# Four graph layers on one core: the order table of every engine rewritten on a grid of 512 places a step instead of 64

## The diff under test

The grid has 512 places a step. The table has new numbers for all operations (an old place times 8 would be the same order), and new waits stand where an operation's inputs were guaranteed by the old order alone. The two waits at the head of PE's step 2 go to the operations that need them. Operations, tiles, buffers and transfers stay; the rotation of the three side banks follows the new order.

```diff
 P = 128
-SLOTS = 64
+SLOTS = 512
 XS = 16.0
 WS = 1024.0
 ES = 1024.0
@@ -38,32 +24,37 @@
 
 
 
-UNIT = range(0, SLOTS, 2)
-SETUP_SLOTS = [2, 8, 16, 22, 28, 34, 40, 46, 52]
+UNIT = range(0, SLOTS, 16)
+SETUP_SLOTS = [16, 64, 128, 176, 224, 272, 320, 368, 416]
 WHEN = {
-    "sync": {"load_xt": [2], "pack": [26, 69], "load_xr": [92], "store": [250]},
-    "gpsimd": {"scale_xt": [15], "split_xt": [19], "split_qk": [30, 32, 36, 39], "shift_xr": [102],
-               "split_x1": [165], "add_bias1": [166], "split_x3": [224], "add_bias3": [229],
-               "rsqrt": [164, 184, 216, 234]},
-    "scalar": {"exp_scores": [68 + u for u in UNIT], "evict_pt": [72 + u for u in UNIT], "xt_high": [20],
-               "qk_high": [26, 33, 41, 48], "v_evict": [80, 82], "r_evict": [104, 143], "o_high": [108, 153],
-               "x_high1": [168], "ax_high1": [173, 177], "xT_high1": [170, 171], "xT_high2": [193, 193],
-               "xT_high3": [228, 234], "exp_gat": [208, 208, 210, 210], "wh_high": [202, 204],
-               "eT_high": [210, 210, 212, 215], "x_high3": [226], "ax_high3": [234, 234]},
-    "vector": {"row_max": [64 + u for u in UNIT], "evict_qk": [24, 31, 39, 44], "sum_inverse": [99, 133],
-               "normalise": [104, 149], "o_low": [111, 153], "add_y0": [156, 160], "mean_var0": [164],
-               "apply0": [166, 166], "xT_low1": [170, 172], "ax_low1": [172, 177], "add_mi1": [177, 180],
-               "add_mj1": [180, 185], "mean_var1": [185], "apply1": [189, 189], "xT_low2": [192, 193],
-               "neighbour_max": [201, 201, 201, 201], "logit_max": [201], "logits": [205, 205, 209, 209],
-               "wh_low": [204, 206], "eT_low": [210, 210, 210, 215], "add_yo": [216, 219], "mean_var2": [220],
-               "apply2": [224, 224], "xT_low3": [229, 234], "ax_low3": [234, 234], "add_mi3": [234, 234],
-               "add_mj3": [234, 234], "mean_var3": [244], "apply3": [254, 254]},
-    "tensor": {"scores": [64 + u for u in UNIT], "transpose_p": [72 + u for u in UNIT],
-               "times_v": [88, 100, 105, 106, 125, 126, 145, 145], "q": [24, 36], "k": [28, 44], "v": [81, 82],
-               "r": [102, 142], "y0": [156, 161], "t1": [170, 170], "ax1": [172, 177], "mi1": [177, 180],
-               "mj1": [181, 185], "t2": [193, 193], "db": [196], "s": [202], "wh": [202, 204],
-               "ta": [210, 210, 212, 215], "yo": [215, 218], "t3": [228, 234], "ax3": [234, 234], "mi3": [234, 234],
-               "mj3": [234, 234]},
+    "sync": {"load_xt": [492], "pack": [989, 1219], "load_xr": [1254], "store": [2757]},
+    "gpsimd": {"scale_xt": [91], "split_xt": [136], "split_qk": [297, 317, 378, 505], "shift_xr": [1062], "split_x1":
+               [1320], "add_bias1": [1323], "split_x3": [1690], "add_bias3": [1753], "rsqrt": [1233, 1370, 1689,
+               1876]},
+    "scalar": {"exp_scores": [584, 600, 616, 632, 648, 664, 680, 696, 712, 728, 745, 760, 776, 792, 808, 824, 840,
+               856, 872, 888, 904, 920, 936, 952, 968, 984, 1000, 1016, 1032, 1048, 1064, 1080], "evict_pt": [638 + u
+               for u in UNIT], "xt_high": [239], "qk_high": [377, 433, 458, 580], "v_evict": [703, 746], "r_evict":
+               [987, 1174], "o_high": [1035, 1237], "x_high1": [1369], "ax_high1": [1420, 1423], "xT_high1": [1398,
+               1437], "xT_high2": [1561, 1572], "xT_high3": [1824, 1846], "exp_gat": [1687, 1698, 1722, 1731],
+               "wh_high": [1641, 1674], "eT_high": [1709, 1728, 1729, 1768], "x_high3": [1818], "ax_high3": [1861,
+               1868]},
+    "vector": {"row_max": [512, 528, 544, 560, 576, 592, 608, 624, 640, 656, 672, 688, 704, 722, 736, 752, 768, 784,
+               800, 816, 832, 848, 864, 880, 896, 912, 928, 944, 960, 976, 992, 1008], "evict_qk": [258, 310, 405,
+               485], "sum_inverse": [855, 1057], "normalise": [980, 1197], "o_low": [1035, 1233], "add_y0": [1243,
+               1265], "mean_var0": [1292], "apply0": [1318, 1319], "xT_low1": [1368, 1399], "ax_low1": [1394, 1398],
+               "add_mi1": [1442, 1451], "add_mj1": [1450, 1477], "mean_var1": [1482], "apply1": [1497, 1498],
+               "xT_low2": [1540, 1546], "neighbour_max": [1574, 1575, 1599, 1612], "logit_max": [1620], "logits":
+               [1623, 1641, 1668, 1697], "wh_low": [1621, 1662], "eT_low": [1692, 1703, 1707, 1721], "add_yo": [1720,
+               1747], "mean_var2": [1751], "apply2": [1771, 1774], "xT_low3": [1823, 1826], "ax_low3": [1836, 1857],
+               "add_mi3": [1861, 1877], "add_mj3": [1876, 1918], "mean_var3": [1959], "apply3": [2228, 2256]},
+    "tensor": {"scores": [512, 528, 544, 560, 576, 592, 608, 624, 640, 656, 672, 688, 704, 720, 736, 752, 768, 784,
+               801, 816, 832, 848, 864, 880, 897, 912, 928, 944, 960, 976, 992, 1008], "transpose_p": [604, 620, 636,
+               652, 668, 684, 700, 716, 732, 748, 764, 780, 796, 812, 828, 844, 861, 876, 892, 908, 924, 940, 956,
+               973, 988, 1004, 1020, 1036, 1052, 1068, 1084, 1100], "times_v": [756, 800, 977, 978, 1041, 1114, 1141,
+               1167], "q": [260, 405], "k": [324, 495], "v": [669, 715], "r": [972, 1133], "y0": [1250, 1270], "t1":
+               [1372, 1408], "ax1": [1401, 1403], "mi1": [1432, 1467], "mj1": [1450, 1474], "t2": [1526, 1538], "db":
+               [1572], "s": [1574], "wh": [1603, 1634], "ta": [1691, 1699, 1722, 1738], "yo": [1733, 1757], "t3":
+               [1798, 1811], "ax3": [1839, 1862], "mi3": [1866, 1873], "mj3": [1871, 1922]},
 }
 SIDE_STAGES = ["q", "k", "v", "r", "y0", "t1", "ax1", "mi1", "mj1", "t2", "db", "s", "wh", "ta", "yo", "t3", "ax3",
                "mi3", "mj3"]
@@ -85,8 +76,8 @@
     NC = D // P
     UNITS = H * NT
     GROUP = 8
-    LAST = 3
-    assert (NT, NC, DH, 2 * UNITS) == (4, 2, 32, SLOTS)
+    LAST = max(s for slots in WHEN.values() for name in slots.values() for s in name) // SLOTS
+    assert (NT, NC, DH, 16 * UNITS) == (4, 2, 32, SLOTS)
     SCORE = 1.0 / DH ** 0.5 / (XS * XS)
     HALF = N // 2
     RING = 4
@@ -780,6 +771,7 @@
 
             def logits(b, t):
 
+                dve.wait_ge(nm2_ready, count(1, b + 1))
                 dve.wait_ge(lz_ready, count(NT, b, t - 1))
                 dve.tensor_scalar(zs[:, t % 2, :], zm[:, t, :], scol[:, t:t + 1], SLOPE,
                                   ALU.add, ALU.mult).then_inc(zs_ready, 1)
@@ -981,6 +973,8 @@
 
             def values(b, i):
                 pe.wait_ge(w_ready, 2)
+                pe.wait_ge(xt_hi, count(1, b + 1))
+                pe.wait_ge(xt_lo, count(1, b + 1))
                 pe.wait_ge(*bank_free("v", i, b))
                 bank = side_bank("v", i)
                 project(bank, "v", i, xt_h, xt_l).then_inc(v_done, 1)
@@ -995,6 +989,7 @@
                 mm.then_inc(r_done, 1)
 
             def output(b, i):
+                pe.wait_ge(w_ready, 3)
                 pe.wait_ge(o_hi, count(NC, b + 1))
                 pe.wait_ge(o_lo, count(NC, b + 1))
                 pe.wait_ge(*bank_free("y0", i, b))
@@ -1011,6 +1006,7 @@
 
             def aggregate(b, L, c):
 
+                pe.wait_ge(setup_dve, 4)
                 pe.wait_ge(x_hi[L], count(1, b + 1))
                 pe.wait_ge(x_lo[L], count(1, b + 1))
                 pe.wait_ge(*bank_free(f"ax{L}", c, b))
@@ -1032,6 +1028,7 @@
 
             def gat_dst(b):
 
+                pe.wait_ge(setup_dve, 9)
                 pe.wait_ge(xT_lo[2], count(NC, b + 1))
                 pe.wait_ge(*bank_free("db", 0, b))
                 bank = side_bank("db", 0)
@@ -1041,6 +1038,7 @@
 
             def gat_src(b):
 
+                pe.wait_ge(xT_lo[2], count(NC, b + 1))
                 pe.wait_ge(*bank_free("s", 0, b))
                 bank = side_bank("s", 0)
                 for t in range(NT):
@@ -1078,9 +1077,6 @@
 
             def step(j):
                 at = WHEN["tensor"]
-                if isinstance(j, int) and j == 2:
-                    pe.wait_ge(w_ready, 3)
-                    pe.wait_ge(setup_dve, 9)
                 for slot in range(SLOTS):
                     for u, b in due(j, slot, at["scores"]):
                         scores(b, u)
```

## What the kernel has to compute

```python
def _layernorm(x, axis=-1, eps=1e-05):
    m = jnp.mean(x, axis=axis, keepdims=True)
    v = jnp.var(x, axis=axis, keepdims=True)
    return (x - m) / jnp.sqrt(v + eps)

# x (16, 512, 256) f32, adj (512, 512) int32, 8 heads of 32
def _L0_gnn_ref(h, adj, ...):                    # attention, masked by adj
    q, k, v = split_heads(h @ Wq.T + bq), ...    # k, v alike
    scores = jnp.where(adj == 0, -inf, einsum('bhqd,bhkd->bhqk', q, k) / sqrt(32))
    return merge_heads(softmax(scores) @ v) @ Wo.T + bo
def _L1_gnn_ref(x, adj, W, b):                   # _L3 is the same with its own W, b
    a, deg = adj.astype(x.dtype), adj.sum(axis=1)
    return deg[None, :, None] * (x @ Wi.T + b) + einsum('ij,bjo->bio', a, x @ Wj.T)
def _L2_gnn_ref(x, adj, W, a_src, a_dst):        # graph attention
    Wh = x @ W
    logits = leaky_relu((Wh @ a_src)[:, :, None] + (Wh @ a_dst)[:, None, :], 0.2)
    return nan_to_num(softmax(where(adj == 0, -inf, logits))) @ Wh
x = _layernorm(x + _L0_gnn_ref(x, ...))
x = _layernorm(x + _L1_gnn_ref(x, ...))
x = _layernorm(x + _L2_gnn_ref(x, ...))
x = _layernorm(x + _L3_gnn_ref(x, ...))
```

## Where the time went without the edit

| what | value |
|---|---|
| time, median of 3 runs | 1317.48 us (1316.32 to 1320.59) |
| the profiled execution: its time, its span | 1316.09 us, 1314.3 us |
| PE busy | 1210.6 us, 92% |
| DVE busy | 1121.6 us, 85% |
| ACT busy | 955.0 us, 73% |
| POOL busy | 403.3 us, 31% |
| mean share of 16 DMA engines, by queue | 15.7% + 0.4% + 0.1% |
| mean granted TensorE clock | 0.98 |

### One profiled run, no edit

One profiled execution on the slowest core, in us unless ns is written; L12 is line 12 of the kernel. 1 busy time (PEld: TensorE's weight loads), 2 busy tenths in 40 slices (PEclk: granted clock), 3 DMA queues, 4 the chain that ended last, 5 costly groups with the idle time before them and its releaser, 6 DMA issues. The chain is left out here.

```text
span 1314.3 us, 30237 instructions
## 1 busy us (share of the span) xinstructions
PE 1210.6 (92%) x10208; PEld 875.2 (67%) x10208; DVE 1121.6 (85%) x2914; ACT 955.0 (73%) x2132; POOL 403.3 (31%) x327
## 2 busy tenths in 40 slices
PE   3878999999999999999999999999999999999765
PEld 1545767777676776767677676767677676766543
DVE  2867989989888998989898898989899898989764
ACT  3878867868686887868688786968868696877221
POOL 2214043241514324151422415142342515122302
PEclk9989999999999999999999999999999999999877
DMA  7212112002121200212121011212111121100000
GB/s 219 51 56 57 26 42 55 20 26 57 41 58 41 57 22 22 57 41 58 41 58 29 29 43 41 58 41 57 41 30 30 41 58 41 41 17 18 1 17 16
DMA packets 56759, 57.66 MB, mean 44 GB/s; under 512 B 7328, under 2 KB 51488, under 8 KB 56608
## 3 DMA queue, kind: packets, MB, share of 16 engines
q1 hardware_dynamic: 56608, 55.74, 15.7%
HBM read 22.15 MB, written 8.39 MB: 23 GB/s over the span
## 5 line engine op out<-in xcount | busy, mean ns | idle before, releaser
L473 ACT ACTIVATE pT<-pt_ps 128x512 f32<-128x512 f32 x512 | 304.8, 596 | 115.5 <-PE pt_ps L928 110.5
L464 ACT ACTIVATE p<-z,nmax 128x512 f32<-128x512 f32 x512 | 369.1, 721 | 8.6 <-DVE nmax L667 7.9
L667 DVE CUSTOM_DVE_ANT_0 z<-s_ps,mask 128x512 f32<-128x512 f32 x512 | 342.0, 682 | 13.3 <-issue 9.3
L928 PE MATMUL pt_ps<-ident,p 128*128 128x128 f32 x2048 | 311.2, 274 | 1.8 <-ACT pT L473 1.7
L928 PEld LDWEIGHTS pt_ps<-ident,p 128*128 128x128 f32 x2048 | 257.0, 142 | 53.3 <-issue 5.5
L921 PE MATMUL s_ps<-qkp 96*128 96x512 f16 x512 | 197.5, 386 | 28.4 <-DVE nmax L667 26.5
L943 PE MATMUL o_ps<-pT,v 128*32 128x256 f32 x2048 | 134.6, 386 | 2.8 <-ACT pT L473 2.8
L422 POOL TENSOR_SCALAR ve<-mv 128x4 f32<-128x4 f32 x64 | 12.4, 193 | 337.4 <-DVE mv L717 337.4
L722 DVE TENSOR_SCALAR res<-res,mv,rstd 128x256 f32<-128x256 f32 x256 | 102.1, 461 | 14.1 <-POOL rstd L426 14.1
L401 POOL TENSOR_TENSOR qk<-qk 128x512 f16<-128x512 f32 x64 | 75.0, 1172 | 106.1 <-ACT qk L486 106.1
L383 POOL TENSOR_TENSOR xt_l<-xt,xt_h 128x1024 f16<-128x1024 f32 x16 | 34.3, 2143 | 234.3 <-ACT xt_h L479 234.3
(11 more groups left out here) (123 smaller groups left out, 2596.1 us busy)
## 6 DMA issues: line engine op xcount, KB each, us to landing
qkp<-qk SPq DMA_DIRECT2D x384, 64.0 KB, 2.1
xt<-xT SPq DMA_DIRECT2D x16, 512.0 KB, 5.3
xr<-x SPq DMA_DIRECT2D x16, 512.0 KB, 4.1
out<-res SPq DMA_DIRECT2D x16, 512.0 KB, 3.2
zm<-adj SPq DMA_DIRECT2D x1, 1024.0 KB, 8.7
eT<-adjT SPq DMA_DIRECT2D x1, 1024.0 KB, 10.7
pT<-wq SPq DMA_DIRECT2D x1, 256.0 KB, 2.9
pT<-wk SPq DMA_DIRECT2D x1, 256.0 KB, 3.2
```

Source lines behind the costliest of these rows:

```text
L464: act.activation(p[:, u % RING, :], z[:, u % RING, :], ACT.Exp, bias=nmax[:, u:u + 1], scale=-1.0, accum_out=sum_p[:, sum_column(u):sum_co ...
L473: act.activation(pT[:, grp % 2, g, :, P * (t % 2):P * (t % 2) + P], pt_ps[u % 2][:].rearrange("p (k q) -> p k q", k=NT), ACT.Copy).then_in ...
L667: dve.tensor_tensor_reduce(z[:, u % RING, :], s_ps[u % 2][:], mask[:, t, :], -SCORE, -FAR, ALU.add, ALU.min, nmax[:, u:u + 1]).then_inc(z_ ...
L928: mm = pe.transpose(pt_ps[u % 2][:, P * k:P * k + P], p[:, u % RING, P * k:P * k + P], ident[:])
```

## Measured

Faster: a run takes 4.5% less time than it did.

| | before | after |
|---|---|---|
| time, median | 1317.6 us (1316.32 to 1320.59) | 1258.47 us (1256.63 to 1260.22) |
| ratio, 95% interval | | 0.9548 (0.9527 to 0.9569) |
| span of the profiled execution | 1314.3 us | 1258.4 us |
| PE busy | 1210.6 us, 92% | 1196.4 us, 95% |
| DVE busy | 1121.6 us, 85% | 1108.7 us, 88% |

The account below looks back on a forecast made before the run. The prediction took TensorE to bound the steady stretch and summed 1317.5 - 10 (inverse-sum transposes) - 8 (row maxima) + 5 (late norm and first norm's queue) = 1304.5 us. It predicted 1304 us, range 1284 to 1326.

Parts of the forecast that it names:

- The bound: TensorE, steady stretch: busy 77.85 of 80 us, so only its gaps can shrink, about 30 us over 1,120 us.
- The prices of the two waits: TensorE, steady stretch: 10 us saved on transposes of inverse sums waiting for rinv, 8 us on scores waiting for row maxima.
- How far the inverse sums move: Transposes go from places 102 and 142 to 972 and 1133; the first 2.4 attention units later, its producer unmoved.
- Which bunch: VectorE: bunches such as four neighbour maxima of 0.685 us at one place hold row maxima up; the new table spreads them.
- The late last norm: Last norm moves from 3.97 to 4.4 steps, close before the next batch's third norm; part of a 5 us charge.
- a store that might hold VectorE up: Rival: late store or GpSimd's order costs VectorE 1.5 us more in each of 16 batches, about 1330 us; slower 0.24.
- The waits of norms for rstd: First norm queued behind a GpSimd split, where norms already wait 6.4 us for rstd; part of the 5 us charge.
- Fill and drain: First 70 us and last 64 us, with gaps of 26.4 and 25.5 us, expected to stay since they hang on data chains.
- The lead of ScalarE: The later place of evict_pt lets ScalarE run further ahead of TensorE; counted at nothing.

## Looking back

### Why the prediction was right in direction and wrong in size

The prediction said: faster, because TensorE bounds the steady stretch and a new order can only take away its waits. That held. The main cause of the measured outcome is that the new lists fit one another so well that TensorE's steady waits all but vanish: from 400 to 480 us it is busy 79.95 of 80 us, against 77.85, its waits of over 0.15 us there have no row left, and the step fell from 76.07 to 73.13 us. The steady part makes 40.9 of the 55.9 us that the profiled span lost, the fill 17.4, and the drain took 2.5 back. VectorE is ahead now: a row maximum ended as little as 0.06 us before the scores that need its bank, and now ends 0.38 us before them at the least. That this table needs its exact order is shown by the same table with its places rounded to the old grid: 1558.69 and 1497.15 us in two roundings, slower than before. That no other table on the old grid could do as well is not shown, and the rotation of the three side banks, which followed the new order, was not tried apart from it.

What failed is the sum, in the sizes of its terms and one sign: it took 18 us off for two waits, which gave some 31 in the steady steps; it charged 5 us for the late norm, which gained 0.77 us a step; and it put the fill at nothing, which gave 17.4. Step by step:

- *The bound.* The gaps in the busy time, 2.15 us in 80, were taken to hold about 30 us. The steady part gave 40.9. A matmul's record reaches beyond the start of the next one. In the new kernel (start, us):

```profile
605.69 0.38 PE L944 MATMUL side_ps<-xt_h,w_hi 128*128 128x512 f16 x1
605.90 0.38 PE L944 MATMUL side_ps<-xt_h,w_lo 128*128 128x512 f16 x1
606.12 0.38 PE L944 MATMUL side_ps<-xt_l,w_hi 128*128 128x512 f16 x1
```

  Starts lie 0.21 to 0.22 us apart and each record lasts 0.38, so that a wait shows as a gap only from some 0.16 us on, and is read too short by as much. Over the 13 steady steps the gaps fell by 27.6 us (28.3 to 0.8), the time by 38.3. The Trainium skill says as much (Perfetto Trace Analysis, "Identifying the Most-Contended Engine"): matmul busy time is no good measure of how near the limit a kernel is, since matmuls are pipelined. The traces agree: a step that read 97% busy had 2.94 of its 76.07 us to give. The share of weight loads, one of the two measures that the page names instead, was 57.38 of 80 us before and 58.88 after, and doesn't show that the new kernel has no long wait left.
- *The prices of the two waits.* 10 us were put on moving the transposes of the inverse sums, 8 us on spreading row maxima. Counted by the distances of starts (how much later a matmul starts after the one before it than at the shortest such distance that the two traces show for the same two forms), the first was worth 12.9 us over the 13 steady steps and the second 18.0. Two waits that the sum left out gave 5.9 us (the first matmuls on x2T) and 4.4 us (the transposes of e; the profile puts their wait down to an eviction that empties a side bank), and some 5 us went to longer distances elsewhere.
- *How far the inverse sums move.* The prediction had the first transpose 2.4 attention units later and its producer where it was. A unit takes 16 places of the new grid: the transpose moves from 816 to 972, which is 9.8 units, and the inverse sums from 792 to 855, 3.9 units. Their distance grows from 1.5 to 7.3 units. That the price came out near is luck in part.
- *Waits priced one by one.* In the old order neither wait is to be had alone. With the transposes moved the kernel took 1326.81 against 1316.25 us: their wait of 0.77 us went and one of 1.47 us for a row maximum came, behind the same copy on VectorE. With the last norm moved out of a bunch, and its store ahead of the packing, it took 1331.31 against 1319.39. The wait stands where it does because VectorE's list is late at that place; which consumer shows it is secondary.
- *Which bunch.* The prediction named the four maxima over the neighbours in the graph-attention layer (`neighbour_max`), which stood at one place of VectorE's list. In the trace of a steady step the longer wait for a row maximum (0.65 us) lies behind eight norms, the shorter (0.23 us) behind the statistics of a norm, the wait for x2T behind the eight norms too, and that for the inverse sums behind the copy that spreads them.
- *The late last norm.* It was charged as a cost of 5 us, with a store that might hold VectorE up. It is a gain: put back alone in the new order it costs 0.77 us a step, 1267.41 us in all (ratio to the kernel before 0.9622 against 0.9548). The feared wait for the store did appear, 12 us a step and 1471.39 us in all, where the norm was moved in the old order with the store behind the packing; in the profile of the new kernel VectorE has no wait for the store. The waits of norms for rstd, which were feared to grow, fell from 6.4 us to none in the steady stretch.
- *Fill and drain.* They were said to stay. The drain grew by 2.5 us, but the fill fell by 17.4. In the first step TensorE runs 256 matmuls now, 294 before (part of the work has moved behind), and its waits for row maxima before the third batch's first scores fell from 13.7 to 7.0 us. The old trace also shows a set of deg_b that took 4.24 us under GpSimd, a wait of 3.8 us behind it, and the lower clock after it; with GpSimd's pass placed later in the old order this stayed (first step 57.9 us). The clock is no part of the gain: at a granted clock of 0.50 stand 13.7 us of the old fill (30.1 to 36.9 and 74.4 to 81.3 us) and 13.6 of the new (24.5 to 38.1). How the 17.4 us divide is not settled.
- *The lead of ScalarE.* It was counted at nothing. Pulling the attention units apart in the old order alone made it slower (1381.55 us), so it is no cause by itself; whether the new table could do without it was not tried.

### What to carry to other kernels

When engines run fixed lists and wait on semaphores, a wait belongs to the list that is late and not to the instruction that shows it: look at what stands ahead of its releaser, and don't sum the prices of single waits. Moving a few places of the settled old order lost every time here (six kernels, 0.8 to 17%), while laying out all lists at once gained 4.5%; so edit such lists together, on a grid that can say which of two neighbours goes first, and keep that order. Take a pipelined engine's headroom from the distance of starts, not from its busy share.

### What the runs showed of the hardware

A norm on VectorE (128x256 f32 from and to SBUF, two scalars) takes 0.40 us, and up to 2.5 us while GpSimd makes a pass; the copy of rinv takes 0.43 or 1.40. Every one of the stretched norms, copies and deg_b rows (over 0.6 us), 32 in the old trace and 46 in the new, lies under a GpSimd row; of the norms that lie under such a row for over 0.1 us, 13 of 28 in the old trace are not stretched. The Trainium skill (GPSIMD Engine Reference, "Key points") says that GpSimd shares its SBUF interfaces with VectorE and contends with some of its instructions; the traces agree. Another group changed the other way, o_l, the low part of the attention's output (150 to 1200 us before, 150 to 1070 us after):

```profile
L695 DVE SCALAR_TENSOR_TENSOR o_l<-o,b_col,o_h 128x512 f16<-128x512 f32 x28 | 34.0, 1214 | 0.0
```

```profile
L686 DVE SCALAR_TENSOR_TENSOR o_l<-o,b_col,o_h 128x512 f16<-128x512 f32 x25 | 18.5, 740 | 0.0
```

With these rows the new kernel has about as many collisions as the old. What changed is where they stand: the 1.33 us copies of rinv are still there, but in the steady steps no listed wait of TensorE lies behind them.

After the old fill's wait of 3.8 us TensorE ran at the lower of its two clock levels: from 75.6 to 81.2 us the granted clock is 0.50, with 1.00 from 60 to 70 us and from 83.5 us on:

```profile
75.60:81.20 5.60, 5.60 (x31) 3.38 (x31) 2.27 (x7) 3.36 (x8) 0.00 (x0) 0.50 0.00 0
```
